# A graph network on one core: 16-bit offsets for the row picks, and a last norm whose scaling is split between two engines

## The diff under test

Two parts. First, the setup writes a second table of the offsets as 16-bit integers (clamped to -1 .. 384); where windows are used, the broadcast loads that table, so that each carries 128 KB, not 256 KB, and the comparison reads 16-bit integers and writes the same 32-bit matrix. Second, in the last norm ScalarE scales five of the eight row groups and GpSimd three; the inverse deviation and the shift have two buffers; and VectorE adds the first half of the next block's residual after the statistics of this block, ahead of its wait for ScalarE's square root.

```diff
@@ -299,6 +303,10 @@
             gate(g, sp)
             sp.dma_start(g.offset_table.rearrange("(g e) -> g e", e=GROUP), offsets[0:G, :]
                          ).then_inc(offsets_written, 16)
+            sp.wait_ge(near_ready, 1)
+            gate(g, sp)
+            sp.dma_start(g.near_table.rearrange("(g e) -> g e", e=GROUP), near_offsets[0:G, :]
+                         ).then_inc(offsets_written, 16)
             sp.wait_ge(bases_ready, 2)
             gate(g, sp)
             sp.dma_start(g.base_table.rearrange("(g j) -> g j", j=TILES), base_rows_i[0:G, :]
...
@@ -379,6 +387,8 @@
                               base_rows[0:G, :].unsqueeze(2).broadcast_to([G, TILES, P]),
                               ALU.subtract).then_inc(offsets_ready, 1)
             dve.wait_ge(offsets_ready, 1)
+            dve.tensor_scalar(near_offsets[0:G, :], offsets[0:G, :], -1.0, float(WINDOW), ALU.max,
+                              ALU.min).then_inc(near_ready, 1)
 
             for j in range(TILES):
                 cols = slice(j * P, (j + 1) * P)
...
@@ -769,11 +779,11 @@
                      ).then_inc(s["windows_loaded"][b], 16)
 
 
-def load_offsets(g, s, sp, runs, i, b, offsets, used):
+def load_offsets(g, s, sp, runs, i, b, table, offsets, used):
 
     sp.wait_ge(s[used][b], i + runs)
     gate(g, sp)
-    sp.dma_start(offsets[b][:, :], g.offset_table[bass.ds(i * 2 * GROUP + b * GROUP, GROUP)]
+    sp.dma_start(offsets[b][:, :], table[bass.ds(i * 2 * GROUP + b * GROUP, GROUP)]
                  .partition_broadcast(P)).then_inc(s["offsets_loaded"][b], 16)
...
@@ -919,13 +930,13 @@
             def general(sp):
                 for i in loop(sp, 0, PAIRS):
                     for b in range(2):
-                        load_offsets(g, s, sp, runs, i, b, offsets, "same_ready")
+                        load_offsets(g, s, sp, runs, i, b, g.offset_table, offsets, "same_ready")
                         zero(i, b)
 
             def windowed(sp):
                 for i in loop(sp, 0, PAIRS):
                     for b in range(2):
-                        load_offsets(g, s, sp, runs, i, b, offsets, "target_rows_found")
+                        load_offsets(g, s, sp, runs, i, b, g.near_table, near_offsets, "target_rows_found")
                         load_windows(g, s, sp, runs, i, b, table, windows)
                         zero(i, b)
...
@@ -1400,7 +1412,10 @@
                 if windowed:
                     load_windows(g, s, sp, 0, i, b, g.x1_table, windows)
                 load_edges(i, b, last)
-                load_offsets(g, s, sp, 0, i, b, offsets, "target_rows_found" if windowed else "same_ready")
+                if windowed:
+                    load_offsets(g, s, sp, 0, i, b, g.near_table, near_offsets, "target_rows_found")
+                else:
+                    load_offsets(g, s, sp, 0, i, b, g.offset_table, offsets, "same_ready")
 
             def over_pairs(windowed):
                 for i in loop(sp, 0, PAIRS - 1):
...
@@ -1990,8 +2005,9 @@
         stats = sb("stats", [P, ROWS, 6])
         row_moments = sb("moments", [P, ROWS, 2])
         root = sb("root", [P, ROWS, 1])
-        inverse = sb("inverse", [P, ROWS, 1])
-        minus_mean = sb("minus_mean", [P, ROWS, 1])
+        inverse = [sb(f"inverse{b}", [P, ROWS, 1]) for b in range(2)]
+        minus_mean = [sb(f"minus_mean{b}", [P, ROWS, 1]) for b in range(2)]
+        ACT_ROWS = 5
         rows_out = [sb(f"rows_out{b}", [P, BLOCK]) for b in range(2)]
         ps_turn = [ctx.enter_context(nc.psum_tensor(f"ps_turn_o{h}", [P, 512], F32)) for h in range(2)]
         pieces = parts_of(g.TAIL_PARTS)
...
@@ -2030,7 +2046,7 @@
             def body(n, i, b, remain, kept):
                 act.wait_ge(s["row_moments"], n + 1)
 
-                act.wait_ge(s["normed"][1 - b], i + b)
+                act.wait_ge(s["shifts_ready"], n)
                 act.activation(root[:, :, :], row_moments[:, :, 1:2], ACT.Sqrt,
                                bias=g.eps_col[:, 0:1]).then_inc(s["rooted"], 1)
...
@@ -2039,10 +2055,10 @@
                 act.wait_ge(s["shifts_ready"], n + 1)
 
                 act.wait_ge(s["out_stored"][b], i * 16)
-                for r in range(ROWS):
+                for r in range(ACT_ROWS):
                     row = slice(r * D, (r + 1) * D)
                     last_row = act.activation(rows_out[b][:, row], total[b][:, row], ACT.Identity,
-                                              bias=minus_mean[:, r, :], scale=inverse[:, r, :])
+                                              bias=minus_mean[b][:, r, :], scale=inverse[b][:, r, :])
                 last_row.then_inc(s["normed"][b], 1)
...
@@ -2074,31 +2090,49 @@
         def _(dve):
             batch_norm_coefficients(g, dve, None, s, 1, moments, scale, shift)
 
-            def body(n, i, b, last):
-                dve.wait_ge(s["z_turned"], n + 1)
-                dve.wait_ge(s["x1_loaded"][b], i * 16 + 16)
-
+            def add_residual(n, i, b, h):
+                if h == 0:
+                    dve.wait_ge(s["z_turned"], n + 1)
+                    dve.wait_ge(s["x1_loaded"][b], i * 16 + 16)
+
+                    dve.wait_ge(s["normed"][b], i)
+                    dve.wait_ge(s["rest_normed"][b], i)
+                cols = slice(h * HALF, (h + 1) * HALF)
+                return dve.tensor_tensor(total[b][:, cols], ps_turn[h][:, :], x1_in[b][:, cols], ALU.add)
+
+            def body(n, i, b, then):
+                add_residual(n, i, b, 1).then_inc(s["residual_added"][b], 1)
+                dve.wait_ge(s["residual_added"][b], i + 1)
                 dve.wait_ge(s["shifts_ready"], n)
-
-                dve.wait_ge(s["normed"][b], i)
-                for h in range(2):
-                    cols = slice(h * HALF, (h + 1) * HALF)
-                    add = dve.tensor_tensor(total[b][:, cols], ps_turn[h][:, :], x1_in[b][:, cols], ALU.add)
-                add.then_inc(s["residual_added"][b], 1)
-                dve.wait_ge(s["residual_added"][b], i + 1)
                 row_statistics(g, dve, s, total[b], stats, row_moments, n)
+                if then:
+                    add_residual(*then, 0)
                 dve.wait_ge(s["rooted"], n + 1)
-                dve.reciprocal(inverse[:, :, :], root[:, :, :]).then_inc(s["inverted"], 1)
+                dve.reciprocal(inverse[b][:, :, :], root[:, :, :]).then_inc(s["inverted"], 1)
                 dve.wait_ge(s["inverted"], n + 1)
-                dve.scalar_tensor_tensor(out=minus_mean[:, :, :], in0=row_moments[:, :, 0:1], scalar=-1.0,
-                                         in1=inverse[:, :, :], op0=ALU.mult,
+                dve.scalar_tensor_tensor(out=minus_mean[b][:, :, :], in0=row_moments[:, :, 0:1], scalar=-1.0,
+                                         in1=inverse[b][:, :, :], op0=ALU.mult,
                                          op1=ALU.mult).then_inc(s["shifts_ready"], 1)
 
-            over_blocks(g, dve, body)
+            add_residual(0, 0, 0, 0)
+            for i in loop(dve, 0, g.BLOCKS // 2):
+                body(i * 2, i, 0, (i * 2 + 1, i, 1))
+                body(i * 2 + 1, i, 1, (i * 2 + 2, i + 1, 0))
+            body(g.BLOCKS - 1, g.BLOCKS // 2, 0, None)
 
         @block.gpsimd
         def _(pool):
             def store(n, i, b, last):
+                pool.wait_ge(s["shifts_ready"], n + 1)
+
+                pool.wait_ge(s["out_stored"][b], i * 16)
+                gate(g, pool)
+                for r in range(ACT_ROWS, ROWS):
+                    row = slice(r * D, (r + 1) * D)
+                    last_row = pool.tensor_scalar(rows_out[b][:, row], total[b][:, row], inverse[b][:, r, :],
+                                                  minus_mean[b][:, r, :], ALU.mult, ALU.add)
+                last_row.then_inc(s["rest_normed"][b], 1)
+                pool.wait_ge(s["rest_normed"][b], i + 1)
                 pool.wait_ge(s["normed"][b], i + 1)
                 gate(g, pool)
                 for a, z in pieces if last else [(0, P)]:
```

More of the change, by code:

```diff
@@ L31 @@
 I32 = mybir.dt.int32
+I16 = mybir.dt.int16
 ALU = mybir.AluOpType
@@ L155, in __init__ @@
         self.offset_table = dram("offset_table", (self.EP,))
+        self.near_table = dram("near_table", (self.EP,), I16)
         self.base_table = dram("base_table", (self.GROUPS * TILES,), I32)
@@ L218, in setup @@
         offsets = sb("offsets", [P, GROUP])
+        near_offsets = sb("near_offsets", [P, GROUP], I16)
         beyond = sb("beyond", [P, GROUP])
@@ L241, in setup @@
         offsets_ready = sem("offsets_ready")
+        near_ready = sem("near_ready")
         offsets_written = sem("offsets_written")
@@ L308, in _ @@
             sp.dma_start(g.bases[:, :], g.base_table.rearrange("(a t) -> a t", a=1)).then_inc(bases_loaded, 16)
-            sp.wait_ge(offsets_written, 16)
+            sp.wait_ge(offsets_written, 32)
             sp.wait_ge(bases_loaded, 16)
@@ L863, in pass_messages @@
```

(17 more changed lines are left out.)

## The program it belongs to

```python
for _ in range(3):                      # message passes
    e = relu(concat([h[src], h[dst]]) @ Wm1 + bm1) @ Wm2 + bm2
    m = segment_sum(e, dst, n_nodes)
    h = relu(concat([h, m]) @ Wn + bn)
x = layernorm(x + h)
Q, K, V, Eh = x @ WQ, x @ WK, x @ WV, edge_attr @ WE
s = exp(clip(sum(K[src] * Q[dst] / sqrt(dh) * Eh), -5, 5))
h = x + segment_sum(V[src] * s, dst) / (segment_sum(s, dst) + 1e-6)
h = batch_norm(h); h = batch_norm(h + relu(h @ W1 + b1) @ W2 + b2)
out = layernorm(x + h)                  # the last norm
```

## Where the time went without the edit

| | |
|---|---|
| median of 3 runs | 5385.8 us |
| profiled execution | 5395.43 us, its span 5393.9 us |
| busy over the span | PE 86%, PEld 70%, POOL 59%, DVE 55%, ACT 34% |
| attention, first and last row-pick matmul | 3633.5 and 4522.0 us |
| last norm, 5150 to 5300 us | ACT busy 136.57, DVE 119.60, PE 59.51 of 150 us; 30 stores issued by POOL; DMA share 0.62 at 214 GB/s; granted clock 0.50 |
| its end, 5320 to 5390 us | ACT 58.15, DVE 48.33 of 70 us; 15 POOL store issues; DMA share 0.73 at 261 GB/s |
| one broadcast of 512 offsets | 256 KB written; 294 in the passes, 98 in the attention |

### Profiler output for the unedited kernel

One profiled execution on the slowest core, in us unless ns is written; L12 is line 12 of the kernel. 1 busy time (PEld: TensorE's weight loads), 2 busy tenths in 40 slices (PEclk: granted clock), 3 DMA queues, 4 the chain that ended last, 5 costly groups with the idle time before them and its releaser, 6 DMA issues. The chain is left out here.

```text
span 5393.9 us, 119789 instructions
## 1 busy us (share of the span) xinstructions
PE 4628.8 (86%) x30208; PEld 3752.2 (70%) x30208; DVE 2941.7 (55%) x8276; ACT 1842.7 (34%) x3788; POOL 3159.4 (59%) x3430
## 2 busy tenths in 40 slices
PE   7799999977999999889999998009999997989933
PEld 7677777766777777677777776008888886854422
DVE  3355554533554555334554544766666675755577
ACT  2222222222222222232222222654444443223388
POOL 1488888832888888417888886117888885000001
PEclk9899999999999999999999999559999998999955
DMA  8799999977888888787888887879999997830357
GB/s 274 222 200 200 200 199 202 199 214 255 171 170 169 171 171 169 169 299 165 169 171 171 169 170 143 317 262 198 204 204 203 204 205 172 270 129 0 113 195 248
DMA packets 730867, 1043.10 MB, mean 193 GB/s; under 512 B 99257, under 2 KB 553366, under 8 KB 730806
## 3 DMA queue, kind: packets, MB, share of 16 engines
q0 software_dynamic: 315568, 455.80, 42.9%
q1 hardware_dynamic: 411862, 585.50, 37.0%
q10 hardware_dynamic: 3376, 1.12, 0.1%
HBM read 660.90 MB, written 381.12 MB: 193 GB/s over the span
## 5 line engine op out<-in xcount | busy, mean ns | idle before, releaser
L734 POOL DMA_DIRECT2D sums<-window_sums_m x1176 | 1082.5, 1412 | 156.5 <-issue 75.7
L666 POOL DMA_INDIRECT gathered_m<-sums,numbers_m x784 | 779.5, 994 | 260.9 <-issue 239.5
L1081 ACT COPY window_sums_m<-ps_sum_m 128x512 f32<-128x512 f32 x588 | 315.7, 589 | 1408.1 <-PE ps_sum_m L1022 1403.3
L1008 PE MATMUL ps_turn_m<-target_row_m,windows_m 128*128 128x128 f32 x4704 | 625.1, 276 | 0.0
L964 PE MATMUL ps_msg_m<-Wm2n_sb,hidden_m 128*128 128x128 f32 x4704 | 579.8, 276 | 2.7 <-issue 2.7
L1008 PEld LDWEIGHTS ps_turn_m<-target_row_m,windows_m 128*128 128x128 f32 x4704 | 576.3, 193 | 0.0
L1022 PE MATMUL ps_sum_m<-messages_m,spread_m 128*128 128x128 f32 x4704 | 573.6, 275 | 2.4 <-DVE messages_m L1136 2.4
L950 PE MATMUL ps_hidden_m<-turned_m,Wm_sb 128*128 128x512 f32 x1176 | 554.0, 593 | 0.0
L954 PE MATMUL ps_hidden_m<-turned_m,Wm_sb 128*128 128x512 f32 x1176 | 552.6, 592 | 0.0
L1022 PEld LDWEIGHTS ps_sum_m<-messages_m,spread_m 128*128 128x128 f32 x4704 | 548.9, 192 | 2.9 <-DVE messages_m L1136 2.9
L964 PEld LDWEIGHTS ps_msg_m<-Wm2n_sb,hidden_m 128*128 128x128 f32 x4704 | 547.2, 191 | 5.1 <-ACT hidden_m L1062 5.1
(11 more groups left out here) (167 smaller groups left out, 7474.5 us busy)
## 6 DMA issues: line engine op xcount, KB each, us to landing
offsets_m<-offset_table SPq DMA_DIRECT2D x294, 256.0 KB
sums<-window_sums_m POOLq DMA_DIRECT2D x588, 128.0 KB
sums<-window_sums_m POOLq DMA_DIRECT2D x294, 192.0 KB
sums_in_u<-sums SPq DMA_DIRECT2D x98, 512.0 KB
sums<-new_sums_u POOLq DMA_DIRECT2D x98, 512.0 KB, 4.6
windows_m<-sums SPq DMA_DIRECT2D x392, 128.0 KB
windows_m<-sums SPq DMA_DIRECT2D x196, 192.0 KB
attn_sums<-zeros SPq DMA_DIRECT2D x99, 272.0 KB, 3.3
```

Of the source, the lines that this page charges most:

```text
L666: pool.indirect_dma_start(out=into, out_offset=None, in_=table, in_offset=bass.IndirectOffsetOnAxis(ap=index, axis=0)).then_inc(s["gathere ...
L734: pool.dma_start(window_of(table, bases[j], j), rows_in, accum_op=ALU.add).then_inc(s["scattered"][b][j], 16)
L1008: mm = pe.matmul(to, windows[b][:, FIRST[j] + c, :], target_row[b][:, FIRST[j] + c, :], start=(c == 0), stop=(c == SPANS[j] - 1))
L1081: last = act.copy(window_sums[b][:, 4 * u:4 * u + 4, :].rearrange("p c f -> p (c f)"), ps_sum[u][:, :])
```

## Timing with the edit

Change in run time: -0.94%.

The changed kernel took 5332.07 us (median of 4 runs, 5329.48 to 5345.58) against 5386.36 us for the kernel before: a ratio of 0.9906, with a 95% interval of 0.9894 to 0.9919, 54 us less. Its profiled execution has a span of 5343.7 us, 50.2 us shorter than before.

The account below looks back on a forecast made before the run. It took TensorE to bound the passes, TensorE's idle share and GpSimd's gathers to limit the attention's gain, and VectorE to pace the changed norm: 5385.8 - 20 - 25, about 5342 us; predicted 5343, range 5310 to 5378.

Parts of the forecast that it names:

- the message passes gain nothing: Message passes: TensorE is busy 700 of 700 us, so a lighter offset broadcast saves zero in the three passes.
- the attention gains 20 us from fewer bytes: Attention: DMA engines stand at 0.96 and each group moves 128 KB less, 7%; 20 us saved.
- VectorE's wait of 105.8 us for offsets: Attention: quoted beside TensorE's 61.3 us wait for gathered rows, with the DMA engines at 0.96.
- The bound of 64 us from TensorE's idle time: Attention: TensorE is busy 650 of 700 us; its idle share bounds the gain at about 64 us in the stage.
- the third that was taken of it: Attention: gathers issued by GpSimd still pace part of the stage, so a third of about 64 us counts: 20 us.
- the norm saves 25 us: Last norm: 0.6 us saved on each of 34 kept blocks, 0.3 on the other 15; 25 us.
- The block was put at 4.4 us: Last norm: VectorE sets the pace, 3.99 us of work and 0.4 us of semaphore gaps, against 5.0 us before.
- 0.6 was forecast: Last norm: 0.6 us saved on each of the 34 kept blocks, from 5.0 to about 4.4 us.
- the 15 blocks that load their input were given 0.3 us: Last norm: 15 blocks also load z, with the DMA share at 0.73 already, so 0.3 us saved on each.
- GpSimd stays hidden: Last norm: GpSimd is hidden if three rows take under about 3.5 us beside the 0.53 us store issue.
- The way to a slower end: Last norm: GpSimd at 2 us a row, block 6.5 us, norm 74 us longer, about 5440 us; slower given 0.08.

## Review

### Why the prediction was right, and where its terms were off

The prediction was 5343 us (5310 to 5378), faster; the kernel took 5332 us. The main cause of the gain is the last norm: its change alone took the kernel from 5384.8 to 5349.5 us, 35 of the 54 us; the 16-bit offsets alone took it to 5366.9 us, 18 us.

**That the message passes gain nothing** was right. TensorE is busy 700 of 700 us in a pass, and the DMA share of 0.92 there was no limit. With the 16-bit offsets in the attention alone the ratio was 0.9969, with them in the passes too 0.997.

**That the attention gains 20 us from fewer bytes** was right in its cause, a little high in its size: 13 us by the traces (from the first to the last row pick 882 to 889 us with broadcasts of 256 KB, 871 to 873 with 128 KB), 16 to 18 us by the medians of the three runs that change only the offsets. Fewer bytes are shown as the cause: when each 16-bit broadcast was made as long as the 32-bit one, the gain vanished (ratio 1.0002, row picks 886.1 us). VectorE's wait of 105.8 us for offsets, which the prediction quoted in support, was no part of it: asking for 32-bit offsets earlier cut that wait to 20.9 us and gained nothing (ratio 0.9994). The bound of 64 us from TensorE's idle time was also far too wide, and the third that was taken of it had no row behind it: that 20 us came near is luck. A nearer bound stands in GpSimd's own waits in the attention. First those of the kernel before, 3640 to 4515 us (us in total, times, longest):

```profile
POOL gathered_t L666 <- issue: 109.1, 358, 0.4
POOL attn_sums L734 <- issue: 11.7, 31, 0.7
POOL gathered_t L666 <- ACT numbers_t L1548: 9.3, 2, 6.8
POOL attn_sums L734 <- DMA attn_sums<-window_sums_t: 6.7, 6, 1.8
POOL gathered_t L666 <- DMA attn_sums<-window_sums_t: 6.1, 20, 0.3
POOL attn_sums L734 <- ACT window_sums_t L1572: 6.0, 2, 4.9
```

and those after, 3640 to 4490 us:

```profile
POOL gathered_t L676 <- issue: 102.0, 335, 0.3
POOL gathered_t L676 <- DMA attn_sums<-window_sums_t: 12.2, 40, 0.3
POOL gathered_t L676 <- ACT numbers_t L1563: 4.1, 1, 4.1
POOL attn_sums L744 <- ACT window_sums_t L1587: 3.5, 1, 3.5
POOL attn_sums L744 <- issue: 2.6, 9, 0.6
```

Nearly every gather has a fixed gap of some 0.3 us before it. Beside those gaps GpSimd waited 33.7 us before (11.7 + 9.3 + 6.7 + 6.0) and 10.2 us after (4.1 + 3.5 + 2.6), of which 7.6 us are two single waits at the stage's start. From 3700 to 4400 us, behind that start, such waits came to 10.3 to 15.4 us in the six traces with one broadcast of 256 KB a group, the 16-bit one among them (14.7), and to 2.1 to 4.3 us in the four with one of 128 KB.

The shortest groups, in which GpSimd has no such wait, take 8.87 us from first gather to first gather in the kernel before as in the one after. The mean group before took 9.07 us, so 98 times 0.2 us, some 20 us, were to be had at most (an estimate from these two figures). The mean after is 8.9 us. That GpSimd's issuing sets this floor is read from the traces and was not tried by an experiment.

**That the norm saves 25 us** was the term that was too small: it saved 34 us in the trace, 35 by the run with that part alone. The mechanism was the one forecast: ScalarE sheds 56 us of row activations (155.4 to 99.0), VectorE becomes the pace, and its wait for the root (19.5 us) disappears behind half an add. Both halves are needed, as two loops of nearly the same length had set the pace together. With the rows split but no early add the kernel gained 11 us: ScalarE then idled 72.6 us ahead of the root and VectorE's loop took 4.79 us a block. With the early add but all rows on ScalarE it gained 17 us, and ScalarE took 4.56 us a block with hardly a wait. With both, 35 us and 4.15 us.

Two sizes were off. The block was put at 4.4 us, 3.99 of work and 0.4 of semaphore gaps, and came to 4.15: blocks take 3.96 and 4.34 us in turn. The gaps came out as forecast and the work did not: over the 30 blocks from the reciprocal of block 2 to that of block 32 VectorE was busy 118.31 us before and 113.53 after, overlaps counted once, which is 3.94 and 3.78 us a block, and idle for 1.01 and 0.37. VectorE's independent instructions start before the one ahead of them ends: in one block of the trace after the reciprocal begins at 5238.64 while the early add runs until 5238.72. So the early add hides more than the wait for the root, and such a block saved 0.8 us where 0.6 was forecast. And the 15 blocks that load their input were given 0.3 us for fear of the DMA share; they saved 0.58 (5.03 to 4.45), nearly as much as expected of the others. That the total came within 11 us is partly luck: the attention was put 2 to 7 us too high and the norm 10 too low, with opposite signs.

**That GpSimd stays hidden** was right: three rows take 1.3 us and the store's issue 0.57, in a block of 4.15. Its rows did not slow VectorE either, though they run beside VectorE's (in the same block GpSimd from 5239.28 to 5240.58, an add until 5239.91, the row statistics from 5240.04): the add took 677 ns (686 before) and the row statistics 279 (278). The Trainium skill's page "SBUF — State Buffer", section "Who interferes with whom", says that a VectorE instruction with at most one SBUF input outside its two-port modes doesn't contend with GpSimd; the trace agrees by those two numbers, the add having its other operand in PSUM.

The way to a slower end, GpSimd at 2 us a row, did not come about: a row took 0.438 us.

### What to carry to other kernels

When two engines meet several times a block and both are busy for most of it, work out each one's own loop (its instructions and the waits that it can't fill): moving work off one only exposes the other, here 11 and 17 us apart and 35 together. Work that doesn't depend on an answer is best placed between asking for it and using it. A wait in a profile is a limit only if its end comes last: cutting VectorE's wait for offsets by 85 us gained nothing, while bytes taken off busy transfer engines gained 13 to 18 us.

### What the runs showed of the hardware

One transfer more of 128 KB a group cost the attention 65 us (row picks 872.4 to 937.9 us), 0.67 us a group, while the same 128 KB taken off an existing transfer gave back 13 us. The moved bytes per second hardly changed (193 and 192 GB/s). The added transfer also made the offsets land later, 4.9 us after their request and not 3.9, and why it costs so much stays open.

Reading the broadcast in runs of 512 bytes, not 1024, cost nothing: 873.0 against 872.3 us of row picks, with 6.6% more packets. The Trainium skill's page "DMA: Bandwidth & Descriptors", section "Specifications", gives 512 bytes as the smallest transfer for line rate; this run is in keeping with that at 512 bytes and shows nothing below it.

GpSimd scales a 128x128 32-bit tile by a column and adds a column in 438 ns; ScalarE's activation for the same tile took 479 ns by its own record and some 400 in a row of eight (3.17 us), as each starts before the one ahead has ended.
